# Cross-attention and mixture of experts on one core: the preparation and output of attention laid out over the pair steps

**Profile.** One profiled execution on the slowest core, in us unless ns is written; L12 is line 12 of the kernel. 1 busy time (PEld: TensorE's weight loads), 2 busy tenths in 40 slices (PEclk: granted clock), 3 DMA queues, 4 the chain that ended last, 5 costly groups with the idle time before them and its releaser, 6 DMA issues.

```text
span 297.5 us, 5404 instructions
## 1 busy us (share of the span) xinstructions
PE 235.9 (79%) x1341; PEld 176.5 (59%) x1342; DVE 155.8 (52%) x592; ACT 131.4 (44%) x228; POOL 106.9 (36%) x129
## 2 busy tenths in 40 slices
PE   7449886788879787896969994389999999999700
PEld 7227543454645463453548983278888988889600
DVE  5689074554546545764827693134544545455316
ACT  3650747586353344683433440134454554545200
POOL 6245033452204430733534557313332323323310
PEclk9995979979995988777689999669999999999955
DMA  6700460062000100101111122211111111111048
GB/s 200 299 1 0 159 197 1 11 211 70 4 8 28 36 11 9 36 18 37 38 55 30 45 58 79 72 36 38 54 45 40 44 38 43 45 36 38 16 152 271
DMA packets 19835, 19.41 MB, mean 65 GB/s; under 512 B 2866, under 2 KB 16503, under 8 KB 19814
## 3 DMA queue, kind: packets, MB, share of 16 engines
q1 hardware_dynamic: 16704, 14.66, 15.6%
q0 software_dynamic: 2272, 4.24, 4.3%
q10 hardware_dynamic: 838, 0.25, 0.4%
HBM read 12.60 MB, written 6.73 MB: 65 GB/s over the span
## 4 chain that ended last, share of the span: by engine, by line
PE 57%; DVE 20%; issue 9%; SPq 4%; ACT 3%; DMA 3%; POOL 2%; another core or an unknown queue 2%; POOLq 0%; ACTq 0%; DVEq 0%
PE work L591 12%; PE st L569 6%; PE opv L579 6%; PE st L570 6%; PE st L571 6%; PE opv L664 4%; PE work L638 3%; PE st L654 3%; DVE nmx L950 2%; PE work L683 2%; PE work L541 2%; SPq L365 2%; SPq L364 2%; PE work L695 2%
## 5 line engine op out<-in xcount | busy, mean ns | idle before, releaser
L501 POOL DMA_INDIRECT yr<-xb,ridx x39 | 38.4, 986 | 78.4 <-DVE xb L881 77.1
L481 POOL DMA_INDIRECT xg<-xs,row x32 | 32.7, 1021 | 34.6 <-DVE row L1029 25.5
L732 ACT ACTIVATE qt<-st 128x512 f32<-128x512 f32 x39 | 23.3, 598 | 49.1 <-PE st L571 39.4
L569 PE MATMUL st<-split,qs_odd 128*128 x78 | 36.0, 461 | 10.6 <-DVE qs_odd L869 6.0
L591 PE MATMUL work<-wd_s,xnT 128*128 x312 | 42.3, 279 | 1.1 <-DVE xb L881 1.1
L869 DVE TENSOR_TENSOR qs_odd<-work,qs_odd 128x128 fp32r<-128x128 f32 x39 | 11.3, 291 | 54.6 <-ACT qs_odd L736 54.0
L809 ACT ACTIVATE ex<-st 77x1024 f32<-77x1024 f32 x32 | 32.6, 1021 | 16.5 <-PE st L654 15.4
L591 PEld LDWEIGHTS work<-wd_s,xnT 128*128 128x128 f32 x312 | 38.8, 195 | 1.6 <-issue 1.6
L950 DVE TENSOR_REDUCE nmx<-work 128x4 f32<-128x308 f32 x64 | 26.6, 472 | 18.2 <-PE work L638 18.2
L570 PE MATMUL st<-split,qs_odd 128*128 x78 | 32.5, 416 | 0.0
L571 PE MATMUL st<-split,qs_odd 128*128 x78 | 32.0, 411 | 0.0
(11 more groups left out here) (166 smaller groups left out, 384.3 us busy)
## 6 DMA issues: line engine op xcount, KB each, us to landing
wgu_s<-wgu_dram SPq DMA_DIRECT2D x8, 512.0 KB, 5.1
xb<-xg SPq DMA_DIRECT2D x39, 65.0 KB
wd_s<-wd_dram SPq DMA_DIRECT2D x8, 256.0 KB, 4.2
xs<-yr SPq DMA_DIRECT2D x4, 512.0 KB, 5.1
xb<-x_dram SPq DMA_DIRECT2D x4, 256.0 KB, 5.2
yr<-xb,ridx POOLq DMA_INDIRECT x39
xg<-padrow SPq DMA_DIRECT2D x8, 65.0 KB
xg<-xs,row POOLq DMA_INDIRECT x32
```

The source lines that it names most:

```text
L481: pool.indirect_dma_start(out=xg, out_offset=bass.IndirectOffsetOnAxis(ap=row[:, t, k:k + 1], axis=0), in_=xs[:, t, k, :], in_offset=None) ...
L501: pool.indirect_dma_start(out=yr, out_offset=bass.IndirectOffsetOnAxis(ap=ridx[:, slot:slot + 1], axis=0), in_=ysb[:, slot, :], in_offset= ...
L569: nc.tensor.matmul(st[:, 2 * n + c % 2, :], ehi[:, c % 2, :], whi_e, start=True, stop=False)
L732: nc.scalar.activation(sg[:, c % 2, :], st[:, c % 2, :], ACT.Silu).then_inc(s_silu, 1)
```

**Timings so far.**

| quantity | value |
|---|---|
| median of three runs | 299.25 us |
| the profiled execution's own time | 299.29 us |
| its span in the trace | 297.5 us |
| PE busy | 235.9 us (79%) |
| DVE busy | 155.8 us (52%) |
| ACT busy | 131.4 us (44%) |
| POOL busy | 106.9 us (36%) |
| chain of waits: PE, DVE, issue | 57%, 20%, 9% |

**Reference program.**

```python
# x (4, 512, 128), ctx (4, 77, 96); 16 heads of 8; 8 experts, 512 hidden, top 2
x = x + xattn(layernorm(x), ctx)
x = x + moe(layernorm(x))

def xattn(x, y):
    q = (x @ Wq.T + bq).reshape(b, l, 16, 8)
    k, v = split((y @ Wkv.T + bkv).reshape(b, m, 16, 16))
    att = softmax(q . k / sqrt(8), over the 77 context rows)
    return (att . v) @ Wo.T + bo

def moe(x):                                   # x is (2048, 128)
    top_v, top_i = top_k(x @ gate.T, 2)
    p = softmax(top_v)
    return sum over the two experts e of p_e * ((silu(x @ wg_e.T) * (x @ wu_e.T)) @ wd_e.T)
```

**Change tried.** Each step of preparation and output is placed on a pair step by a table (`during`), in the place of a queue that gave three or four a step; `Q(1,*)` and the first four maxima of batch 1 move before the first pair. The maxima go by quad, then by tile of rows, in the place of the other way round. GpSimd walks the same list. Norms 1 to 3 are on GpSimd. The low part of q is taken from PSUM with the bias, and the second copy of q in SBUF is gone. Two of the four memsets of `ks` are on GpSimd. Statistics of the second norm ("M2"), its power ("R2"), the second copy of the rows ("SE"), the last part of "K" ("KE") and of the table ("TE") are steps of their own. The last batch's output takes tiles 0 to 8 ("KE" with tile 8), with the second table at tiles 1 and 2. TensorE's idle transposes (`FILL`) stand at other places.

```diff
-FILL = {"T": 6, "Y": 16}
+FILL = {("X", 0): 18, ("P", 0): 8, ("Q", 0): 6, ("T", 0): 6, ("T", 1): 6, ("T", 2): 6, ("A", 2): 12, ("Y", 2): 20, ("K", 1): 12}
...
+        def during(b):
+            new, old, late = b + 2, b - 1, b + 1
+            q3 = [("Q", late, 3)] if b else []
+            at = {0: ([], q3 + [("R", late, 1, 0), ("R", late, 1, 1), ("M", new), ("R1", new), ("N", new), ("XB", new)]),
+                  1: ([("O", old, 1)], [("R", late, 1, 2), ("R", late, 1, 3)]),
+                  2: ([("A", old)], [("R", late, 2, 0), ("R", late, 2, 1), ("W", old), ("M2", old), ("R2", old)]),
+                  3: ([], [("R", late, 2, 2), ("R", late, 2, 3), ("X", new)]),
+                  4: ([("N2", old), ("SE", old)], [("R", late, 3, 0), ("R", late, 3, 1), ("P", new)]),
+                  5: ([("Y", old)], [("R", late, 3, 2), ("R", late, 3, 3), ("O", b, 0), ("Q", new, 0), ("G", old)]),
+                  6: ([], [("Q", new, 1), ("T", late), ("G2", old), ("R", new, 0, 0), ("R", new, 0, 1)]),
+                  7: ([("K", old), ("G3", old)], [("Q", new, 2), ("R", new, 0, 2), ("R", new, 0, 3), ("KE", old)])}
+            if b == B - 2:
+                at = {0: ([], q3 + [("R", late, 1, lt) for lt in range(LT)]),
+                      1: ([("O", old, 1)], [("R", late, 2, 0), ("R", late, 2, 1)]),
+                      2: ([("A", old)], [("R", late, 2, 2), ("R", late, 2, 3), ("W", old), ("M2", old), ("R2", old)]),
+                      3: ([], [("R", late, 3, lt) for lt in range(LT)]),
+                      4: ([("N2", old), ("SE", old)], []),
+                      5: ([("T", late)], [("Y", old), ("O", b, 0)]),
+                      6: ([], [("G", old)]),
+                      7: ([("G2", old), ("G3", old)], [("K", old), ("KE", old)])}
...
+        steps = [("M", 0), ("R1", 0), ("KP", 0), ("N", 0), ("KP", 1), ("KP", 2), ("KP", 3), ("M", 1), ("X", 0), ("KB", 0), ("P", 0), ("VP", 0),
+                 ("KB", 1), ("KB", 2), ("KB", 3), ("R1", 1), ("N", 1)]
+        steps += [("Q", 0, i) for i in range(QD)]
+        maxima = [("R", 0, i, lt) for i in range(QD) for lt in range(LT)]
+        steps += maxima[0:4] + [("X", 1)] + maxima[4:8] + [("P", 1)] + maxima[8:10] + [("VC", 0)] + maxima[10:13] + [("Q", 1, 0)] + \
+            maxima[13:16] + [("Q", 1, 1), ("T", 0), ("Q", 1, 2), ("XB", 0), ("XB", 1), ("KL", 0)]
+        steps += [("Q", 1, 3)] + [("R", 1, 0, lt) for lt in range(LT)]
+        highs = {3: 0, 6: 1, 7: 2, 9: 3, 25: 4, 26: 5, 27: 6, 28: 7}
+        lows = {4: 0, 7: 1, 9: 2, 13: 3}
+        scatters = {PAIRS * b + 2 * PAIRS + j: [(b, n) for n in part] for b in range(B - 2)
+                    for j, part in ((0, range(6)), (2, range(6, 8)))}
...
+            steps.append(("S", b, j))
+            steps += before_v
             if n and n % 2 == 0:
                 steps.append(("V", (n - 2) // PAIRS, (n - 2) % PAIRS // 2))
+            steps += after_v
...
+            if n == 3 * PAIRS:
+                steps += [("TB", 0), ("TE", 0)]
...
+        steps += [("L", -1), ("V", last, QD - 1), ("D", 2, 0), ("D", 2, 1), ("D", 2, 2), ("D", 2, 3)]
+        tiles = ([("O", last, 1), ("D", 2, 4), ("D", 2, 5)], [("A", last), ("TB", 1), ("D", 2, 6), ("D", 2, 7)],
+                 [("TE", 1), ("W", last)], [("M2", last), ("R2", last)], [("N2", last), ("SE", last)],
+                 [("Y", last)], [("G", last), ("GX", last)], [("G2", last), ("G3", last)],
+                 [("K", last), ("KE", last)] + [("D", 3, n) for n in range(4)], [("TB", 2)] + [("D", 3, n) for n in range(4, 8)],
+                 [("TE", 2)])
...
# GpSimd
-            pool.memset(stack_in, 0.0).then_inc(s_pool, 1)
+            for i in range(2, QD):
+                pool.memset(ks[:, i].rearrange("p b g m -> p (b g m)").bitcast(F32), 0.0).then_inc(s_kz2, 1)
...
+            pool.memset(stack_in, 0.0).then_inc(s_pool, 1)
...
+            for s in steps:
+                kind = s[0]
+                b = s[1]
+                if kind == "R1":
+                    rstd_1(b)
+                    if b == 0:
+                        constants()
+                elif kind == "N" and b:
+                    pool.wait_ge(s_rstd1, b + 1)
+                    for t in range(LT):
+                        ins = pool.tensor_scalar(xn[:, b, t, :], xb[:, b, t, :], mv1[:, b, t, 0:1], rstd1[:, b, t:t + 1],
+                                                 ALU.subtract, ALU.mult)
+                    ins.then_inc(s_xnp, 1)
...
# ScalarE and VectorE, "P"
-                    nc.scalar.activation(qhi[:], w[:], ACT.Identity, bias=bq_s[:])
-                    nc.scalar.activation(qt[:, 0, :], w[:], ACT.Identity, bias=bq_s[:]).then_inc(s_qt, 1)
+                    nc.scalar.activation(qhi[:], w[:], ACT.Identity, bias=bq_s[:]).then_inc(s_qt, 1)
...
-                    V.tensor_tensor(qlo[:], qt[:, 0, :], qhi[:].bitcast(F32), ALU.subtract).then_inc(s_qlo, 1)
+                    V.scalar_tensor_tensor(qlo[:], w[:], bq_s[:, 0:1], qhi[:].bitcast(F32), ALU.add, ALU.subtract).then_inc(s_qlo, 1)
```

More of the change, by code:

```diff
@@ L230, in from_values @@
[L230 to L239, removed]
-            b, j = divmod(n, PAIRS)
[L241 to L248, removed]
+        def during(b):
[18 more added lines that the diff above has]
+                      7: ([("G2", old), ("G3", old)], [("K", old), ("KE", old)])}
+            there = lambda s: (s[1] >= 0 and s[1] < B)
+            return {j: tuple([s for s in part if there(s)] for part in parts) for j, parts in at.items()}
@@ new lines, in xattn_moe @@
+        steps += [("Q", 1, 3)] + [("R", 1, 0, lt) for lt in range(LT)]
[3 more added lines that the diff above has]
+                    for j, part in ((0, range(6)), (2, range(6, 8)))}
+        for n in range(B * PAIRS):
+            b, j = divmod(n, PAIRS)
+            before_v, after_v = during(b)[j]
+            steps.append(("S", b, j))
+            steps += before_v
@@ L249, in xattn_moe @@
             if n and n % 2 == 0:
                 steps.append(("V", (n - 2) // PAIRS, (n - 2) % PAIRS // 2))
[L251 to L264, removed]
-        last = B - 1
[L268 to L271, removed]
+            steps += after_v
@@ new lines, in xattn_moe @@
+            if n in highs:
+                steps.append(("E", highs[n]))
+            if n in lows:
+                steps.append(("LP", lows[n]))
+            steps += [("D", *s) for s in scatters.get(n, ())]
+            if n == 3 * PAIRS:
+                steps += [("TB", 0), ("TE", 0)]
+        last = B - 1
+        steps += [("L", -1), ("V", last, QD - 1), ("D", 2, 0), ("D", 2, 1), ("D", 2, 2), ("D", 2, 3)]
[4 more added lines that the diff above has]
+                 [("TE", 2)])
@@ L272, in xattn_moe @@
+        for c in range(PHASE_AT[2] + 2):
+            steps += [("L", c)] + (tiles[c] if c < len(tiles) else [])
         tail = {("O", last, 1), ("A", last), ("W", last), ("Y", last), ("G", last), ("K", last)}
-        reader = {"X": (s_xnT, lambda b: b + 1), "P": (s_qt, lambda b: b + 1), "Q": (s_qs, lambda b, i: QD * b + i + 1),
-                  "R": (s_mx, lambda b, lt, i: NT * b + QD * lt + i + 1), "T": (s_nm, lambda b: b + 1),
+        reader = {"X": (s_xnT, lambda b: b + 1), "P": (s_qlo, lambda b: b + 1), "Q": (s_qs, lambda b, i: QD * b + i + 1),
+                  "R": (s_mx, lambda b, i, lt: NT * b + LT * i + lt + 1), "T": (s_nm, lambda b: b + 1),
@@ L423, in rstd_1 @@
                 pool.tensor_tensor(rstd1[:, b], ve1[:, b], negpow[:], ALU.pow).then_inc(s_rstd1, 1)
[L425 to L438, removed]
@@ L457, in _ @@
[L457 to L471, removed]
@@ L477, in rstd_2, with constants @@
                 pool.tensor_tensor(rstd2[:], ve2[:], negpow[:], ALU.pow).then_inc(s_rstd2, 1)
[L479 to L482, removed]
+            def constants():
+                pool.wait_ge(s_pool, 5)
+                for first in (ROW_HI, ROW_LO, ROW_KLO):
+                    rows = stack_in[:, int(first == ROW_LO)].rearrange("p i (g r) -> p i g r", g=G)[:, :, :, first:first + DH]
+                    pool.affine_select(out=rows, in_=rows, compare_op=ALU.not_equal, fill=1.0, base=0,
+                                       pattern=[[-G * DH, QD], [-DH, G], [-1, DH]], channel_multiplier=1).then_inc(s_sel, 1)
+                pool.memset(vp[:], 0.0).then_inc(s_pool, 1)
+                pool.memset(padrow[:], 0.0).then_inc(s_pool, 1)
+                pool.memset(euler[:], EULER).then_inc(s_pool, 1)
+                pool.memset(ks_last[:].bitcast(F32), 0.0).then_inc(s_pool, 1)
+                pool.affine_select(out=before[:], in_=before[:], compare_op=ALU.is_gt, fill=0.0, base=0,
+                                   pattern=[[1, P]], channel_multiplier=-1).then_inc(s_cst, 1)
+                pool.memset(ones[:], 1.0).then_inc(s_cst, 1)
+                pool.iota(lane[:], [[1, E]], base=0, channel_multiplier=0,
+                          allow_small_or_imprecise_dtypes=True).then_inc(s_cst, 1)
```

(99 more changed lines are left out.)

57 lines of the change are left out of this document (18 added, 39 removed).

**After the run.** The changed kernel took 285.41 us (median of ten runs, 281.46 to 288.91) beside 299.19 us for the kernel before: 13.8 us less, or a ratio of medians of 0.954. The profiled execution of the changed kernel took 288.43 us, near the top of its range; its span is 286.7 us, 10.8 us under that of before.

What follows compares the result with a forecast made beforehand. The end was taken to follow when the last batch's places are ready, through handover, padding and tiles, with no engine full in the loop. Terms 7 + 1 + 3 - 3 gave 8 us less, 291 us; forecast 291.5 us, between 283 and 301.

Steps and rivals of the forecast that it cites:

- The sum: Whole kernel: loop's handover to the tiles, way to last batch's places, padding, tiles behind; 7 + 1 + 3 - 3 = 8 us less.
- A tile later costs 3 us: Tiles: last batch's places finished with tile 8, not 7, and the eight paddings come behind them; 3 us lost.
- a third of some 20 us of idle time, 7 us: Attention loop, 111 us: steps placed one by one should meet fewer unready producers; 7 us gained.
- The opening: Hole at 20 to 25 us behind a norm on DVE: norm 1 on GpSimd returns about 2 us, partly spent; 1 us net.
- The handover: Loop to tiles: second table, begun on DVE at 144.07 us, leaves it, and the 2.77 us hole behind shrinks; 3 us gained.
- The rival: GpSimd in common order holds up a power or norm; loop gains nothing, later tile costs 3 us: 303 us; slower 0.15.

**Why the prediction was right, and where its terms were off.**

The forecast was 291.5 us, between 283 and 301, faster with a chance of 0.70. Measured were 285.41 us beside 299.19: the side was right and the time inside the range, but the gain was 13.8 us and not 8.

**The main cause, outright:** attention hands over to the tiles 15.8 us earlier (129.11 against 144.87 us), since TensorE waits less and runs more of its work at the upper clock. Up to the last exp its idle time fell from 29.9 to 19.5 us and its busy time from 110.4 to 106.7 us, with length times (1 minus clock) down from 20.7 to 11.9 us. No single part carries this; the parts need each other. The new order of steps, with the split table, alone took 298.35 us beside 300.8, 2.4 us of gain: its pairs were 4.8 us shorter, but the opening, with batch 1's first steps in it, 4.4 us longer. All of the rest with the old order took 294.5 beside 299.2, 4.7 us. The whole change but for the second copy of q, put back, took 297.1 beside 300.8: 10 us of the 13.8 were gone. The old idle transposes put back cost 4.6 us, and batch 1's steps put back behind the first pair 4.2 us (by the ratios with intervals 6.9 and 7.3 us).

The forecast's terms beside the two traces, in us gained:

| stretch | forecast | measured |
|---|---|---|
| opening, to the first exp | 1 | 1.6 |
| pairs, first to last exp | 7 | 12.5 |
| last exp to tile 0 | 3 | 1.7 |
| tile 0 to the paddings | -3 | -3.9 |
| sum | 8 | 11.9 |

Behind that 0.4 us are gained and 1.4 lost, which makes the 10.8 us between the two spans; by the medians of ten runs the gain is 13.8.

**The sum ran along the right path, with one waypoint misread.** It said that the end follows the moment of the last batch's places (where each of its rows goes with its expert), and took 176.5 us for it. The places were ready at 174.4 us; the paddings waited until the sync engine had issued the load of tile 10, at 176.5. In the changed kernel the places do set the paddings, at 164.6 us, and tile 11's data follow 17.8 us behind (18.2 before). With the places a tile earlier in the changed kernel, the time fell from 285.4 to 282.3 us.

**"A tile later costs 3 us": right size, by two errors that cancel.** The places moved by two tiles, from behind tile 6 to behind tile 8, and the first of the two cost little, as the paddings waited for the load of tile 10 anyway: with the places behind tile 7 the first padding is issued 1.6 us after tile 8's multiplications begin. Before, the sync engine turned to the paddings 1.6 us after tile 8's multiplications began, and now 4.7 us after: 3.1 us. The kernel with the places a tile earlier was 3.1 us faster by medians and 2.6 by ratios.

**The term that was mis-sized: "a third of some 20 us of idle time, 7 us" for the loop.** From the first exp to the last, the pairs went from 105.6 to 93.1 us, 12.5 us. The idle time itself was forecast well: TensorE's in the pairs was 19.2 us and fell by 5.2. What the sum had no term for is busy time, which fell by 7.3 us, from 86.4 to 79.2. Part of it is batch 1's first steps, moved into waits of the opening: batch 0's pairs have 16.7 us of TensorE's work in the place of 20.1, and with these steps put back they took 27.7 us in the place of 22.1. The forecast named these steps only as a cost in the opening. The other part is the clock, which it named, 0.80 and 0.73 at the loop's end, and gave no term. In the last batch the clock went from 0.73 to 1.00 and TensorE's busy time from 18.98 to 15.62 us, which is 3.4 of the 4.1 us saved there; with the old idle transposes put back the clock there was 0.73 and 0.84. The forecast did not speak of the transposes at all, which the diff moves.

**The second copy of q was not priced.** It is a copy of 0.69 us four times, off the busiest engine, and looks like 3 us at most. But it stands between a matmul of TensorE and the low part that TensorE's next step needs. With it, the clock in 25 to 30 us was 0.59 in the place of 1.00 and the first exp came 3.3 us later, of which 1.5 us are beyond what a second execution of the opening without the copy shows. One low part took 2.39 us in the place of 0.74, as both its operands were then in SBUF while GpSimd subtracted; batch 1, where it fell, took 4.5 us more. In the kernel before no low part took over 0.88 us, so this is not where the change gained. And the last batch took 3.1 us more with no copy in it, beside a stall of ScalarE of 2.9 us for an unknown queue. So the 10 us are measured, but that all of them are the copy's is not shown.

**The opening: right size, wrong reason.** The forecast was 1 us from norm 1 on GpSimd; 1.6 us came. With the norms alone put back on VectorE the first exp stayed at 33.1 us, so the norms gave nothing there. TensorE does more work in the opening than before (27.6 us in the place of 23.9) at a higher clock: it was 0.59 in 20 to 25 us and 0.50 in 25 to 30, and is 1.00 in both. The second copy of q put back moved the first exp to 36.4 us, and copy, norms and memsets together to 36.9. The old transposes and the memsets, each put back alone, had it at 35.0 us, which the new opening itself reached in another execution (34.9), so their share is not shown.

**The handover: too high.** Forecast were 3 us from the table leaving it and a shorter hole behind it. From the last exp to tile 0 it is 2.9 us against 4.6, a gain of 1.7 us: tile 0 had begun at 144.87 us, while the table was being worked out, and the chain of waits, which went through the table until 147.4 us, was read as if the tiles stood behind it. The hole behind it did not shrink. Before, tile 2 began 5.4 us after tile 1; now tile 3 begins 7.6 us after tile 2, where the tiles ahead of it are 2.5 us apart. In both kernels ScalarE stands still there (3.1 us; 3.2 and 2.3 us) for what the profile calls an unknown queue, so that stall was taken for one of the table.

**The rival** (GpSimd bound to the common order holds something up, 303 us) did not happen. VectorE waited 0.4 us in all for a power of the second norm (1.2 before), and the one new wait of size is 2.5 us of TensorE, once, for a norm on GpSimd. A trace of it is at the handover: GpSimd's last scatters ahead of tile 0 stand behind such a power (1.95 us, from 118.29 us), and TensorE waits 1.1 us for tile 0's rows.

**What to carry to other kernels.**

Where TensorE is the busiest engine and its clock moves between two levels, price a wait by what it does to the clock behind it too: with TensorE idle for 1.7 us at one place just ahead of the last batch, the 6.8 us that began within that wait ran at the lower level, and with twelve idle transposes at that wait and others behind it TensorE stayed at the upper one. Read the granted clock for every stretch that a change touches, and ask of each step in a chain from TensorE back to TensorE whether it can go. When several parts are changed together, take each out of the whole and also put each in alone: here the order alone gave 2.4 us, and its absence cost 9. Look at a second execution before a shift of 1 or 2 us in one trace is given a cause. And what a serial stretch waits for (here the places, ahead of the eight paddings) belongs ahead of work that can wait.

**What the runs showed of the hardware.**

- A VectorE subtraction of 128x512 took 0.69 us, and 2.39 us where it fell beside a GpSimd subtraction of 128x1024 (2.36 us), with all operands in SBUF; with one operand in PSUM it took 0.74 us beside the same one. The Trainium skill ("SBUF — State Buffer", section "Who interferes with whom") says that a VectorE instruction with two SBUF inputs contends with a GpSimd instruction that reads SBUF, and one with at most one such input, outside the modes that use two ports, does not; both traces agree.
- The same kernel's spans go with its mean clock: of the changed kernel's runs the shortest had 279.7 us at 0.925 and the longest 287.1 us at 0.894. A forecast for such a kernel has some 1.3% to either side in it before any change.
- ScalarE, and in some traces VectorE, stood still for 2 to 7 us in front of an instruction for which the profile gives an unknown queue as releaser, two to four times in a trace behind the opening, at changing places (ScalarE up to 102.1, 153.2 and 185.2 us before, up to 137.7, 140.5 and 168.4 us after). What it is wasn't tried.
- The same opening, run in two kernels whose steps agree up to tile 7, had its first exp at 33.1 us with a clock of 1.00 in 25 to 30 us, and at 34.9 us with 0.69.
